# Third layer's opening reordered, and the late expert weights issued behind the value projections

**Trace summary.** The page is one execution under the profiler, slowest core; times in us unless marked ns, Lnnn a source line. Parts: engine busy times, 40 slices in busy tenths (PEclk is TensorE's granted clock), DMA queues, the critical chain, the costliest instruction groups (busy, mean ns, idle before and its releaser), DMA issues. The chain is left out here.

```text
span 855.9 us, 12578 instructions; the slowest of 8 cores (846.6 to 855.9 us)
## 1 busy us (share of the span) xinstructions
PE 778.0 (91%) x4211; PEld 595.7 (70%) x4211; DVE 622.9 (73%) x1441; ACT 444.6 (52%) x901; POOL 213.5 (25%) x292
## 2 busy tenths in 40 slices
PE   5689977789899998999999999999797999989998
PEld 4244435667886778868698776898566887767777
DVE  5799986898767887678866788755545666678852
ACT  4776623666357564476643756543343333545561
POOL 0354410358312562224612335300300000000000
PEclk9699997899999999999999999999999999999999
DMA  6100003002001020001020040000399200300000
GB/s 169 65 1 0 1 0 131 1 26 99 26 1 50 2 81 20 26 8 43 2 100 25 1 109 2 1 1 1 83 378 287 94 1 1 111 1 1 1 1 13
DMA packets 17440, 42.00 MB, mean 49 GB/s; under 512 B 7392, under 2 KB 8960, under 8 KB 15328
## 3 DMA queue, kind: packets, MB, share of 16 engines
q1 hardware_dynamic: 15424, 30.33, 11.7%
q0 software_dynamic: 1664, 10.34, 3.5%
q10 hardware_dynamic: 288, 0.52, 0.2%
HBM read 36.67 MB, written 0.26 MB: 43 GB/s over the span
## 5 line engine op out<-in xcount | busy, mean ns | idle before, releaser
L1617 DVE SCALAR_TENSOR_TENSOR dr_qkv<-bank,dr_cw,dr_qkv 128x511 f32<-128x511 f32 (+2 forms) x96 | 70.8, 745 | 1.9
L1333 ACT ACTIVATE dr_X<-bank 128x256 f32<-128x256 f32 x96 | 36.3, 386 | 66.6 <-PE bank L957 66.5
L239 POOL TENSOR_TENSOR shared<-shared 128x512 f32<-128x512 f32 x22 | 28.2, 1284 | 166.2 <-ACT shared L225 131.6
L971 PEld LDWEIGHTS bank<-dr_W,dr_X 128*128 128x128 f32 x384 | 48.8, 191 | 24.5 <-DVE dr_W L1669 19.8
L902 PE MATMUL bank<-xn_fm,dr_wq 128*128 128x512 f32 x128 | 63.5, 622 | 0.0
L971 PE MATMUL bank<-dr_W,dr_X 128*128 128x128 f32 x384 | 52.6, 280 | 9.1 <-DVE dr_W L1669 9.1
L541 POOL TENSOR_TENSOR ma_dbx<-ma_u,ma_b_row 128x512 f32<-128x512 f32 x32 | 42.5, 1334 | 49.6 <-DVE ma_h L651 34.7
L2022 PE MATMUL bank<-e_part,e_w 128*128 128x512 f32 (+1 forms) x200 | 52.6, 406 | 0.8 <-DVE shared L2215 0.8
L1501 POOL COPY dr_Lc<-dr_L 128x256 f32<-128x256 f32 x96 | 51.7, 591 | 0.0
L651 DVE TENSOR_TENSOR_SCAN ma_h<-ma_da,ma_dbx 128x512 f32<-128x512 f32 x32 | 44.7, 1396 | 4.0 <-ACT ma_da L518 3.0
L1669 DVE TENSOR_TENSOR dr_W<-bank,dr_same 128x256 f32<-128x256 f32 x96 | 38.1, 418 | 8.9 <-PE bank L961 7.4
(11 more groups left out here) (386 smaller groups left out, 2060.5 us busy)
## 6 DMA issues: line engine op xcount, KB each, us to landing
e_w<-in_e_w POOLq DMA_DIRECT2D x4, 1328.0 KB, 19.7
dr_wq<-in_dr_wq SPq DMA_DIRECT2D x4, 1024.0 KB, 5.4
e_w<-in_e_w POOLq DMA_DIRECT2D x1, 2560.0 KB, 28.4
e_w<-in_e_w SPq DMA_DIRECT2D x1, 2048.0 KB, 11.9
dr_wg<-in_dr_wg SPq DMA_DIRECT2D x4, 512.0 KB, 7.0
dr_wo<-in_dr_wo SPq DMA_DIRECT2D x4, 512.0 KB, 4.2
mla_wo<-in_mla_wo SPq DMA_DIRECT2D x1, 2048.0 KB, 11.8
mla_wqn<-in_mla_wqn SPq DMA_DIRECT2D x1, 1536.0 KB, 8.1
```

The lines of the kernel that those rows point to most:

```text
L971: last = pe.matmul(ps[WB[j]][:, HW + q * P:HW + (q + 1) * P], X[:, j, q, :], W[:, j, of_pair(q)], start=True, stop=True)
L1333: act.activation(X[:, j].rearrange("p q n -> p (q n)"), ps[XB[j]][:, 0:HW], ACT.Copy).then_inc(sig["xt"], 1)
L1617: ins = dve.scalar_tensor_tensor(out=qkv[:, i, n:], in0=ps[TILE[i]][:, 0:S - n], scalar=cw[:, i, 3 - n:4 - n], in1=qkv[:, i, n:], op0=ALU. ...
```

**Timings so far.**

| what | us |
|---|---|
| median of three runs | 856.48 (855.87 to 857.97) |
| profiled execution, its own time | 857.58 |
| its span on the slowest core, 1 | 855.9 |
| TensorE busy in the span | 778.0 (91%) |
| last statistics of the second layer's end | 610.75 |
| query projections, first start | 619.70 |
| scores, start to end | 623.21 to 625.06 |
| key and value projections, start to end | 624.91 to 632.06 |
| products of keys and values, first start; the wait before it | 633.66; 1.60 |
| the two groups of sums by ones, 8 matmuls each | 1.06 + 1.06 |
| choice of gates on VectorE, start to end | 637.91 to 640.68 |
| first unit's up product, start | 640.34 |
| mixer's last product, start to end | 642.60 to 646.22 |
| one unit at the steady pace (658.08 to 661.09) | 3.01 |

**Computes.**

```python
# mixer of the third layer: linear attention, 16 heads of 16
Q = relu(x @ Wq.T + bq); K = relu(x @ Wk.T + bk); V = x @ Wv.T + bv     # by heads
decay = exp(-pos / n)
Q = Q * decay; K = K * decay
KV = einsum('bhnd,bhne->bhde', K, V)
Ksum = K.sum(axis=2)
Z = 1.0 / (einsum('bhnd,bhd->bhn', Q, Ksum)[..., None] + EPS)
out = einsum('bhnd,bhde->bhne', Q, KV) * Z
s = out @ Wo.T + bo
# gate of the third layer: 16 routed experts (top 2 by sigmoid score, normalised) and a shared one
scores = sigmoid(xf @ gate_w.T)
topv, topi = top_k(scores, 2); topv = topv / topv.sum(-1, keepdims=True)
y = mlp(xf, sw1, sw2, sw3)                      # mlp = (silu(x w1) * (x w3)) w2
for e in range(16): y += mlp(xf, w1[e], w2[e], w3[e]) * dw[:, e]
x = x + s * silu(y)
```

**Patch.** One barrier at the end of the second layer goes. Matmuls on ones ahead of the third layer's transposes are 6 instead of 14. On TensorE, the turning of the gates moves from behind the second unit's up product to between the projections of keys and of values; the first unit's up product goes ahead of the products of keys and values, and the second's, with both first spreads, ahead of the mixer's last product. The projections signal after each half. The sum of keys is taken through a column of ones beside each half of v (a new room for v), which VectorE spreads over the blocks as a scalar. VectorE chooses and splits the gates between the biases of keys and values. GpSimd waits for the value projections (`la["v_ps"]` at 2) before it issues the `late` transfers.

```diff
@@ -1922,14 +1922,13 @@
                     if t == CH - 1:
                         dve.wait_ge(nv["up_x"], CH)
                     row_statistics(dve, g["ln_next"], g["x"], g["next_norm"], t)
-        end_of_iteration(nc, {**sig, **{"dp_" + n: pre[n] for n in pre}, **{"ln_" + n: ln[n] for n in ln}})
-        end_of_iteration(nc, nv)
+        end_of_iteration(nc, {**sig, **{"dp_" + n: pre[n] for n in pre}, **{"ln_" + n: ln[n] for n in ln}, **{"nv_" + n: nv[n] for n in nv}})
 
 
 def linear_attention_weights(nc, ctx, g, d):
 
     loaded = ctx.enter_context(nc.semaphore("la_load"))
-    widths = {"wq": K2 * D, "wk": K2 * D, "wv": K2 * D, "wo": K2 * D, "bk": D, "bv": D, "bo": D, "dec_row": S, "blocks": P, "dec_col": CH, "bq": K2}
+    widths = {"wq": K2 * D, "wk": K2 * D, "wv": K2 * D, "wo": K2 * D, "bk": D, "bv": D, "dec_row": S, "blocks": P, "dec_col": CH, "bq": K2, "bo": D}
     w, at = {}, 0
     for n in widths:
         w[n] = g["shared"][:, at:at + widths[n]]
@@ -1950,7 +1949,7 @@
     W, NE_P = 24, 32
     with ExitStack() as ctx:
         sb = lambda n, s, t=F32: ctx.enter_context(nc.sbuf_tensor(name + "_" + n, s, t))
-        la = signals(nc, keep, "la", "q_ps q qd k_ps ka k v_ps v kv_ps kvm nd den lden rden o out_ps")
+        la = signals(nc, keep, "la", "q_ps q qd k_ps ka k v_ps v one kv_ps kvm nd den lden rden o out_ps out")
         sig = signals(nc, keep, name, "part lg score w a b act h down wt_ps wt_rest wt wb hm high parts up_silu up_sg up_x order")
         loaded, pairs, lw = la_weights
         wq, wk, wv, wo, bq, bk, bv, bo = (lw[n] for n in ("wq", "wk", "wv", "wo", "bq", "bk", "bv", "bo"))
@@ -1958,14 +1957,15 @@
         room = latent["wo"][:].rearrange("p h n -> p (h n)")
         at = lambda i: room[:, 2 * i * S:2 * (i + 1) * S]
         q, rd = (at(i).rearrange("p (k n) -> p k n", n=S) for i in (0, 1))
-        k_, v = (at(i).rearrange("p (t n) -> p t n", n=D) for i in (2, 3))
+        k_ = at(2).rearrange("p (t n) -> p t n", n=D)
+        v = latent["wqn"][:].rearrange("p h n -> p (h n)")[:, 0:CH * K2 * (P + 1)].rearrange("p (t k n) -> p t k n", k=K2, n=P + 1)
         room = latent["wv"][:].rearrange("p h n -> p (h n)")
         o = room[:, 0:2 * S].rearrange("p (k n) -> p k n", n=S)
         kv, ksum = (room[:, 2 * S + i * D:2 * S + (i + 1) * D].rearrange("p (k n) -> p k n", n=P) for i in (0, 1))
         sem, router_pairs, cast, router, w13, w2, owner = weights
 
         part, hp = sb("part", [P, 2, K2, S], F32R), sb("hp", [P, 3, 2, S], F32R)
-        wt, wt3 = g["shared"][0:NE, 6 * S:7 * S], sb("wt3", [3 * NE_P, S], BF16)
+        wt, wt3 = g["shared"][0:NE, 7 * S:8 * S], sb("wt3", [3 * NE_P, S], BF16)
         vals, rep, mr = sb("vals", [P, CH, W]), sb("rep", [P, CH, 8]), sb("mr", [P, CH, W])
         m8, ssum, w = sb("m8", [P, CH, 8]), sb("ssum", [P, CH]), sb("w", [P, CH, NE])
         sg, h = (g["shared"][:, i:i + 2 * S].rearrange("p (r n) -> p r n", n=S) for i in (0, 4 * S))
@@ -1991,6 +1991,8 @@
         @block.gpsimd
         def _(pool):
             for arrived, following in cast:
+                if arrived is sem["late"]:
+                    pool.wait_ge(la["v_ps"], 2)
                 for to, source in following:
                     pool.dma_start(to, source).then_inc(arrived, 16)
 
@@ -2025,6 +2027,7 @@
             def turn_gates():
 
                 pe.wait_ge(sig["w"], CH)
+                pe.wait_ge(la["q"], K2)
                 for t in range(CH):
                     last = pe.transpose(ps[7][0:NE, t * P:(t + 1) * P], w[:, t, :], ident[:])
                 last.then_inc(sig["wt_ps"], 1)
@@ -2033,8 +2036,11 @@
 
                 if u == 0:
                     pe.wait_ge(sem["owns"], 16)
-                if u < 2:
+                if u == 0:
                     pe.wait_ge(sig["wt"], 1)
+                    pe.wait_ge(la["lden"], K2)
+                elif u == 1:
+                    pe.wait_ge(la["o"], K2)
                 else:
                     pe.wait_ge(sig["h"], u - 1)
                 pe.matmul(ps[6 + u % 2][0:rows(u), :], owner[:, u * P:u * P + rows(u)], wt3[:], start=True, stop=True).then_inc(sig["wb"], 1)
@@ -2042,6 +2048,8 @@
             def down(u):
 
                 pe.wait_ge(sig["parts"], u + 1)
+                if u == 0:
+                    pe.wait_ge(la["out"], CH)
                 for t in range(CH):
                     tt = slice(t * P, (t + 1) * P)
                     for n, part_ in enumerate([hp[0:rows(u), u % 3, q, tt] for q in (1, 0)]):
@@ -2049,7 +2057,15 @@
                                          stop=(u == NU - 1 and n == 1), skip_group_check=True)
                 last.then_inc(sig["down"], 1)
 
-            turn_rows(pe, g, 14, 5)
+            def rows_of(w_, what, bank):
+
+                for t in range(CH):
+                    for k in range(K2):
+                        last = pe.matmul(half_bank(bank, t), xn_fm[:, k, t * P:(t + 1) * P], w_[:, k, :], start=(k == 0), stop=(k == K2 - 1))
+                    if t % 2:
+                        last.then_inc(la[what], 1)
+
+            turn_rows(pe, g, 6, 5)
             pe.wait_ge(loaded, 16 * len(pairs))
             pe.wait_ge(g["ln_sig"]["fm"], K2)
             for m in range(K2):
@@ -2057,35 +2073,33 @@
                     last = pe.matmul(ps[Q_ + m][:], wq[:, k, m * P:(m + 1) * P], xn_fm[:, k, :], start=(k == 0), stop=(k == K2 - 1))
                 last.then_inc(la["q_ps"], 1)
             scores()
-            for w_, what, bank in ((wk, "k_ps", K_), (wv, "v_ps", V_)):
-                for t in range(CH):
-                    for k in range(K2):
-                        last = pe.matmul(half_bank(bank, t), xn_fm[:, k, t * P:(t + 1) * P], w_[:, k, :], start=(k == 0), stop=(k == K2 - 1))
-                last.then_inc(la[what], 1)
+            rows_of(wk, "k_ps", K_)
+            turn_gates()
+            rows_of(wv, "v_ps", V_)
+            up(0)
             pe.wait_ge(la["k"], CH)
             pe.wait_ge(la["v"], CH)
+            pe.wait_ge(la["one"], 1)
             for m in range(K2):
                 ms = slice(m * P, (m + 1) * P)
                 for t in range(CH):
-                    pe.matmul(ps[KV + m][:, 0:P], k_[:, t, ms], v[:, t, ms], start=(t == 0), stop=(t == CH - 1))
-                for t in range(CH):
-                    last = pe.matmul(ps[KV + m][:, P:2 * P], k_[:, t, ms], ones[:], start=(t == 0), stop=(t == CH - 1))
+                    last = pe.matmul(ps[KV + m][:, 0:P + 1], k_[:, t, ms], v[:, t, m, :], start=(t == 0), stop=(t == CH - 1))
                 last.then_inc(la["kv_ps"], 1)
+            pe.wait_ge(la["qd"], K2)
+            for m in range(K2):
+                pe.wait_ge(la["kvm"], 2 * m + 1)
+                pe.matmul(ps[DEN[m]][:], ksum[:, m, :], q[:, m, :], start=True, stop=True).then_inc(la["den"], 1)
+            pe.wait_ge(sig["wt_rest"], 1)
             for m in range(K2):
                 pe.wait_ge(la["kvm"], 2 * (m + 1))
-                pe.wait_ge(la["qd"], K2)
-                pe.matmul(ps[DEN[m]][:], ksum[:, m, :], q[:, m, :], start=True, stop=True).then_inc(la["den"], 1)
                 pe.matmul(ps[ND[m]][:], kv[:, m, :], q[:, m, :], start=True, stop=True).then_inc(la["nd"], 1)
-            up(0)
-            pe.wait_ge(la["o"], K2)
+            up(1)
+            spread(0)
+            spread(1)
             for t in range(CH):
                 for m in range(K2):
                     last = pe.matmul(half_bank(OUT, t), o[:, m, t * P:(t + 1) * P], wo[:, m, :], start=(m == 0), stop=(m == K2 - 1))
             last.then_inc(la["out_ps"], 1)
-            up(1)
-            turn_gates()
-            spread(0)
-            spread(1)
             for u in range(2, NU):
                 up(u)
                 spread(u)
@@ -2118,6 +2132,8 @@
             act.wait_ge(sig["order"], 4)
             act.activation(vals[:, :, 0:E], ps[LG][:, 0:CH * E].rearrange("p (t e) -> p t e", t=CH), ACT.Sigmoid).then_inc(sig["score"], 1)
             act.preload_act_table_set("natural_log_exp_and_others")
+            act.wait_ge(sig["wt_ps"], 1)
+            act.activation(wt, ps[7][0:NE, :], ACT.Copy).then_inc(sig["wt_rest"], 1)
             for t in range(CH):
                 act.wait_ge(la["ka"], t + 1)
                 act.activation(k_[:, t, :], k_[:, t, :], ACT.Relu, scale=dec_col[:, t:t + 1]).then_inc(la["k"], 1)
@@ -2127,8 +2143,6 @@
                 act.wait_ge(la["lden"], m + 1)
                 act.activation(rd[:, m, :], rd[:, m, :], ACT.Exp, scale=-1.0).then_inc(la["rden"], 1)
             silu(0)
-            act.wait_ge(sig["wt_ps"], 1)
-            act.activation(wt, ps[7][0:NE, :], ACT.Copy).then_inc(sig["wt_rest"], 1)
             to_part(0)
             for u in range(1, NU):
                 silu(u)
@@ -2169,6 +2183,7 @@
             st.mark(dve.memset(rep[:], -1.0))
             st.mark(dve.memset(w[:], 1.0))
             st.link(dve.memset(wt3[:], 0.0))
+            dve.memset(v[:, :, :, P], 1.0).then_inc(la["one"], 1)
```

(56 more changed lines are left out.)

**Outcome.** Change in run time: +1.4%.

The changed kernel took 867.0 us, median of four executions (866.2 to 868.9), against 856.17 of the kernel before: a ratio of 1.0138, with a 95% interval of 1.0109 to 1.0167. The forecast was 851.5 us, 846.5 to 855. The ratios are of the executions in the fast state alone and not of the two medians, so they can differ a little from the quotient.

What follows compares the result with a forecast made beforehand. TensorE was taken to bound the change's stage. A gain of 10 us, less 4.5 for the late weights and 1 for the clock, left 4.5, maybe 5: 851.5 us predicted, range 846.5 to 855.

Steps and rivals of the forecast that it cites:

- The opening: Third layer's start: with six warming matmuls instead of fourteen, transposes follow the rows; projections begin about 2.7 us earlier in all.
- The barrier's part: End of the second layer: one barrier fewer saves an estimated 0.7 us.
- The order: Third layer: closes waits of about 1.6 us before the key-value product and 3.55 us before the first spread.
- The single terms of the opening and the order: Third layer before the fifth unit: barrier, warming matmuls, closed waits, smaller sums by ones and less low clock, together about 11 us.
- the walk through the order: Third layer, new order followed through: the fifth unit at about 651 instead of 661.09, counted as 10 us.
- The wait for the late weights: Before the fifth unit: weights issued at about 630 hold its start until near 655.5, giving back some 4.5 us.
- the forecast's sharing: Late weights: about 6.0 MB arrive by 646, then the remaining 2 MB at half the rate take about 10 us.
- The other side that the prediction named: Rival: sharing with the next layer's transfers lands the late weights only at about 664; about 860.5 us, no separate chance given.
- The clock behind the wait: Fifth unit, behind the wait for the late weights: a clock drop costs an estimated 1 us.

Runs made afterwards that it cites:

- the second measurement: The changed kernel as it is, run beside the kernel before in a second job on a second chip: 856.25 us, ratio 0.9999.

**Why the prediction was wrong.**

The late weights are the expert weights that the fifth unit is the first to need. The change has three parts: a shorter opening (one barrier fewer, 6 matmuls on ones for 14), a new order of the work on the compute engines, and a delay of the late weights' transfers, which are issued behind the value projections.

**The main cause: the change gains nothing, because the late weights take back what the order wins; the higher number of the first measurement came with a lower clock on some cores.** Beside the kernel before, on a chip where no core ran low, the changed kernel took 856.25 us against 857.03, ratio 0.9999 (0.9985 to 1.0013). With only the delay of the late transfers taken out it took 845.6 us, ratio 0.9872 (0.9844 to 0.9899). The kernel before took 857.0 us in the one job and 857.3 in the other, so the delay costs 10.7 us (11.0 if each is taken against its own kernel before), and opening and order together win 11.8. With the old opening, and both kernels in one job, the delay costs 10.0 us (858.5 against 848.5). The forecast, 851.5 us with 855 at most, misses 856.25 too.

**The other 11 us of the measured 867.0 against 856.17.** In the profiled execution cores 0 and 1 ran TensorE at a granted clock of 0.81 for most of 161 us, from 615.4 on, and took 864.5 and 862.2 us; the others took 847.0 to 854.3. All executions of that measurement had two to six cores at a mean clock of 0.947 or less. The prediction had no term for this. On a second chip the same kernel had no such core in ten executions. On a third it had them in all, at 868.4 us, but there the kernel before had them too, in all seven, at a median of 873.4 us, and so had the change without its delay (860.3) and the change with the old opening (869.5). So this clock needs no part of the change. That the change had no hand in it in the first measurement is not shown: the chip of that measurement was not identified, nor whether the kernel before was timed on the same one. The kernel before took 854.4 to 858.0 us there, against at least 872.7 where the clock is low, and its profiled execution (857.6 us) has no core under 0.971.

**The opening: right, and somewhat oversized.** The forecast was transposes right behind the rows and projections about 2.7 us earlier, perhaps 0.5 less for a low clock. From the last statistics to the first query projection the trace of the second measurement (core 1, as in all that follows) shows 6.94 us (609.82 to 616.76) where it was 8.95 (610.75 to 619.70): 2.0 us. The barrier's part was put at 0.7; from the last statistics to the layer's first transfer issue it is 0.2 (1.76 us before, 1.53 after). The transposes ran partly at 1.2 GHz, 1.63 us against 1.12. The opening alone brought the kernel from 857.3 to 854.3 us.

**The order: right, and somewhat undersized.** The forecast had the fifth unit ready at about 651, that is 39.2 us behind the layer's first transfer issue (651 less 611.8, the issue of before at 612.51 moved by the barrier's 0.7). TensorE stood ready for it at 657.77 - 8.83 = 648.9, with the issue at 611.35: 37.6 us. The waits for the gates are gone from the trace. The single terms of the opening and the order had been put at about 11 us, and the walk through the order used 10; with the delay taken out, 11.3 had come by the sixth unit.

**The wait for the late weights: this term failed.** The prediction saw that they would be late: transfers issued at about 630 (629.92 measured), alone at first, then beside the next layer's, so that the fifth unit waits. It put the wait at 4.5 us and the fifth unit at 655.5, 43.7 us behind the issue; measured were 8.83 us and 46.4. Of the 4.3 us more, 1.6 are the earlier readiness just told: nothing moves the landing with it. The other 2.7 are a later landing, and there the forecast's sharing was wrong: it had 6.0 MB arriving alone by 646, and the last 2 MB at half the rate.

Packets, MB and the share of the 16 engines by queue show it; q0 carries the late weights, q1 the next layer's. Changed kernel, core 1, 630 to 646 us (there is no q1), then 650 to 657.6; last, the kernel before from 645.2 to 648.2, again without q1:

```profile
q0 software_dynamic: 617, 6.28, 102.1%
```
```profile
q1 hardware_dynamic: 1521, 2.20, 95.0%
q0 software_dynamic: 145, 0.45, 16.0%
```
```profile
q0 software_dynamic: 144, 0.43, 48.4%
```

- Up to 646 the count was right: 6.28 MB had come (of 8.16; the 7.97 MB of the prediction are 7968 KB). The next layer's transfers were issued at 642.48, 3.8 us earlier than before where about 2 had been forecast, as they wait for the mixer's last product, but they moved nothing before 648.
- To 650 the late weights went on at 358 GB/s, not at half of 429, with 0.21 MB of the next layer's beside them.
- The last 0.45 MB, among them the last transfer of 96 KB, took from 650.3 to 656.9, while the next layer's moved some 2 MB. In the kernel before, the same tail took 2.9 us (645.2 to 648.1) with nothing beside it. On all eight cores of these two profiles it is 6.1 to 7.1 us against 2.8 to 3.7.

So 1.88 MB took 11.8 us, from 646 to 657.77, where 9.5 to 10 had been forecast. That the forecast came this near is luck: a first part much faster than half the rate and a tail much slower. The difference goes with the next layer's packets in the tail; no run changed that alone. With the tail of the kernel before, the landing would have been some 3.7 us sooner (6.6 less 2.9, an estimate from these two). The other side that the prediction named, a landing only at about 664, did not come: they landed at 657.6 (632.51, the issue of the last one, and 25.1 to its landing).

What the transfers moved on core 1 of the changed kernel from 612 to 672 us, in 40 slices of 1.5 us:

```profile
GB/s 46 279 387 406 395 266 250 267 61 0 0 0 99 333 439 418 418 432 443 425 411 451 424 437 472 426 367 406 337 248 187 180 107 251 442 410 393 464 225 15
```

The late weights begin at the 99, behind three empty slices.

```profile
632.50:642.50 10.00, 10.00 (x42) 6.95 (x41) 5.31 (x11) 5.53 (x8) 0.59 (x2) 1.00 1.09 426
642.50:662.00 19.50, 10.45 (x45) 7.74 (x44) 6.35 (x13) 3.70 (x6) 0.00 (x0) 0.76 1.05 333
```

These are the same core's stretches ahead of and behind the next layer's issue (granted clock, DMA share, GB/s last). 426 GB/s belong to the late weights alone, as the 429 that the prediction took; in the second stretch TensorE is busy for 10.45 of 19.5 us.

**The clock behind the wait: undersized.** One microsecond was allowed. The fifth unit took 5.4 us instead of 3.0, with the granted clock at 0.53, so 2.4 us. The Trainium skill, "TensorE: Matmul & The Clock Gate", Part 1, says that an idle array falls back to 1.2 GHz and that renewed work brings back 2.4 GHz; the trace agrees, with 0.53 behind the idle 8.83 us and 1.00 a unit later.

**The sum.** By the sixth unit, 51.6 us behind the layer's issue before (664.08 less 612.51), the changed kernel stands at 51.85 (663.20 less 611.35), and without the delay at 40.2 (651.14 less 610.90). Of the 11.3 us won there nothing is left: the idle time took 8.8, the clock 2.4, and 0.4 was lost ahead of the wait (the fifth unit could start at 37.6, without the delay at 37.2). In the old order the same delay is free: opening and delay take 854.2 us, the opening alone 854.3, since there the weights land about 1.8 us before the fifth unit wants them. What the delay costs is set by the speed of the work ahead of it.

**What to carry to other kernels.**

When a change makes the compute ahead of a load faster and also issues that load later, both eat its slack, and so does every other transfer that the faster compute starts sooner: move all of them in the sum (here the slack went from 1.8 us in the old order to minus 8.8, and issuing at once was worth 10.7 us). Read what each queue moves from the packets before a share is assumed: the bulk went at nearly the full rate, and the last 0.45 MB took 6.6 us instead of 2.9. Before a difference of a few per cent on eight cores is explained by the code, read the span and clock of each core, and run the kernel before in the same job.

**What the runs showed of the hardware.**

A third granted clock, 0.81, for a long time: about 161 us in four profiles (the changed kernel twice, its variants with the late transfers at once and with the old opening), on two or four cores each, and 15.2 us or less elsewhere. Both cores of a pair (0 and 1, 2 and 3, 4 and 5) fell and rose within 0.3 us of each other. The long stretches began 5 to 10 us after the clock had risen to 2.4 GHz at the third layer's start, and a fall to 1.2 GHz during the wait did not end them. The Trainium skill, "TensorE: Matmul & The Clock Gate", Part 1, names a peak-current limiter that takes a whole die to 13/16 of the clock, which is 0.8125, when three of its cores run dense matmuls. The level agrees. In the first profiled execution of the changed kernel only one pair of its die fell: cores 2 and 3 have no record at 0.81. One chip had about 161 us of it in each of the three profiles taken on it, another at most 15.2 us in four profiles, three of which show it, and a third none in two. Why was not tried.

Small packets at the end of one queue's transfers were slow beside another queue's large ones: 145 packets with 0.45 MB took 6.6 us beside some 2 MB of the next layer's, and 144 with 0.43 MB took 2.9 us alone.
